# Last state first behind the loop, a dummy product ahead of the logits, an earlier row copy and one bias product, in an audio tower kernel

## The chip, the cores and the metric

One core of one Trainium2 chip runs the whole program in one launch. The metric is the device time of one execution in microseconds; the kernel before takes 491.0 us, the median of three runs (490.4 to 491.26).

## The reference, cut to what matters

The input x is 64 sequences of 256 frames with 256 features. All stages are fp32:

```
h = layernorm(concat(conv over 16-frame blocks, std, max) @ proj + b) * g + b + position   # 64 x 16 rows
h = h + rwkv attention(layernorm(h))            # k, v, r products, a scan over 16 steps, output product Wo
h = h + mixture(layernorm(h))                   # gate logits, softmax, threshold 0.1, 8 experts of 256x256
x = layernorm(h)
y = two-layer LSTM(x)                           # 16 steps, gates of 4 x 256, exp / tanh / sigmoid
h = h + layernorm(gelu(y @ proj_w.T + proj_b) + x) * g + b
h = h + fp4 feed-forward(h)                     # inputs, weights and inner rows rounded in blocks of 16,
                                                # 256 -> 2 x 704, silu(gate) * up, 704 -> 256
```

## The kernel before, in words

There are 1024 rows (16 steps of 64 sequences), in 8 tiles of 128 rows; a tile holds two steps. The middle stages go in two groups of four tiles (g = 0, 1). Each engine has its program written out by hand: the order of calls in its block is the order of its queue, and semaphores are the only tie between engines. An engine that waits holds everything behind it. So a change of order inside one block can put another wait at the head of that engine's queue.

*TensorE (L1481 on).* After the convolution and the attention products come turn_second(0) (8 transposes of the normed rows, L1571), gate_logits(0) (L1596, products of 128x128 by 128x8), expert_groups (L1606; one group is one pair of experts for one tile, 6 fp32r products of 128x512, L1587, in the order high rows by high weights, high by low, low by high; the first low product waits for x_split), turn_gates (L1615, L1618), gate_bias (L1621, L1626) and wo(1) (L1557, products at L1491), which waits for VectorE's quotient. The logits wait for xt2_ready, the copy of the turned rows that ScalarE makes. fp32 products show as two passes in the trace (so x16 is 8 logits products), fp32r products as one. The helper keep_warm (L1483) exists and is called nowhere.

*ScalarE (L604 on)* copies and scales: keep_rows(g) (L689, copy of the turned rows), high_rows(g) (L693, their fp32r high half), scale_pair(m) (L708, L716, two expert outputs by their gates, into six slots that GpSimd's sums free again), weight_magnitudes(p) (L725, L730, for rounding the feed-forward weights), lstm_act, lstm_tanh, keep_state0/1 (L744, L750), last_norm (L786), keep_xq, gate_of (L800), row_magnitudes, inner_magnitudes, gelu. *GpSimd (L376 on)* does root powers (L398), sums of scaled expert outputs (add_scaled, L452), low halves (low_rows, L440), weight products (weights_unit, L460), and in the last stage inner_unit and inner_scaled (L483). *VectorE (L970 on)* does statistics, gates (to L1158), the quotient (L1125), the LSTM's sums (lstm_pre, L1222) and cells (L1227 to L1239), and in the last stage inner_product (L1306), inner_scales, inner_round (L1281, L1282) and residual (L1321).

*The loop.* Layer 1 of the LSTM runs one step behind layer 0. In odd steps TensorE adds a projection(j) (L1736): the bias row enters as two fp32r products of one row (ones times the high half, ones times the low half of the bias, L1745), then four passes of the fp32 product (L1747). Beside the recurrence the finished tiles are normed and rounded, and the weights are rounded and turned. When the loop ends (TensorE at about 411 us), the last state of layer 1 and with it projection(7) is still to come, and rows of tile 6 are half done.

*The last stage.* For each tile j TensorE does gate_up(j, 0) and gate_up(j, 1) (12 and 6 products, L1778), ScalarE gate_of(j), VectorE product and block scales, GpSimd inner_unit(j), ScalarE inner_magnitudes(j), VectorE inner_round(j), GpSimd inner_scaled(j); TensorE turns the rounded rows (turn_hqa, turn_hqb, the latter waiting for res_ready), ScalarE copies them, and TensorE multiplies down (L1811, twelve passes of 256 columns); VectorE adds the residual and a DMA stores the tile.

Of the kernel before, what the change touches and what calls it, by code (L numbers as in the profile page):

```python
# [5 lines left out]
F32 = mybir.dt.float32  # L6
I32 = mybir.dt.int32
F32R = mybir.dt.float32r
BF16 = mybir.dt.bfloat16
ALU = mybir.AluOpType  # L10
# [3 lines left out]
P = 128  # L14
# [28 lines left out]
def program(nc, a, out):  # L43
    with ExitStack() as ctx:
# [79 lines left out]
        wT = sb("wT", [E, GR])  # L124
        ones = sb("ones", [1, P])

        ones_r = sb("ones_r", [1, P], F32R)
        bias_parts = sb("bias_parts", [1, 2, D], F32R)
        h0T = sb("h0T", [P, 2, DC, SEQ])
# [246 lines left out]
        def _(pool):  # L376
# [11 lines left out]
            pool.memset(cst[:], 0.0).then_inc(state_zero, 1)  # L388
            pool.memset(ones[:], 1.0).then_inc(ones_made, 1)
            link(pool.memset(power[:], -0.5))  # L390
# [40 lines left out]

            def low_bias():
                pool.wait_ge(bias_high, 1)
                pool.tensor_tensor(bias_parts[:, 1], rows[0:1, 3, :], bias_parts[:, 0].bitcast(F32), ALU.subtract
                                   ).then_inc(bias_low, 1)

            def low_rows(g):
# [159 lines left out]
            inner_unit(6)  # L597
            inner_scaled(5)
            inner_scaled(6)
            inner_unit(7)  # L600
            inner_scaled(7)

        @block.scalar
        def _(act_e):  # L604
# [54 lines left out]
            def bias_row():  # L659
                e.wait_ge(ones_made, 1)  # L660
                e.activation(ones_r[:], ones[:], ACT.Identity)
                e.wait_ge(vectors_in, 16)
                e.activation(bias_parts[:, 0], rows[0:1, 3, :], ACT.Identity).then_inc(bias_high, 1)

# [193 lines left out]
            scale_pair(12)  # L858
            weight_magnitudes(1)
            scale_pair(13)  # L860
            keep_rows(1)
            scale_pair(14)
            high_rows(1)
# [30 lines left out]
            for t in range(4, T):  # L894
# [26 lines left out]
                if t % 2 and t < T - 1:  # L921
                    gelu((t - 3) // 2)
                    exp_back()

            last_norm(6)
            lstm_act(1, T)
            keep_xq(5)
            lstm_tanh(1, T)
            gate_of(0)
            keep_state1(T - 1)  # L930
            row_magnitudes(6)
            gelu(7)
            inner_magnitudes(0)
            gate_of(1)
            gate_of(2)
# [25 lines left out]
            keep_hqa(5)  # L961
            keep_hqb(5)
            keep_hqa(6)
            inner_magnitudes(7)
            keep_hqb(6)
# [4 lines left out]
        def _(e):  # L970
# [443 lines left out]
            for t in range(4, T):  # L1414
# [16 lines left out]
                if t >= 5 and t % 2:  # L1431
                    rows_unit((t - 5) // 2)
                    rows_round((t - 5) // 2)
            skip_stats(6)
            gained(6)
            final_rows(6)
            lstm_pre(1, T)
            last_scale(6)
            rows_unit(6)
            lstm_step(1, T)  # L1440
            inner_product(0)
            rows_round(6)
            inner_scales(0)
            inner_round(0)
            inner_product(1)
            inner_scales(1)
# [24 lines left out]
            inner_round(5)  # L1471
            inner_product(7)
            inner_round(6)
            residual(4)
            inner_scales(7)
            residual(5)
# [5 lines left out]
        def _(e):  # L1482
# [113 lines left out]
            def gate_logits(g):  # L1596
                e.wait_ge(xt2_ready, g + 1)
                if g == 0:
                    e.wait_ge(exp_ready, 2 * G)
                for i in range(GT):  # L1600
                    j = GT * g + i
                    ins = chain(ps[:, 4, i * E:(i + 1) * E],
                                [(xt[:, cc, j * P:(j + 1) * P], gatew[:, cc]) for cc in range(DC)])
                ins.then_inc(logits_ready, 1)
# [35 lines left out]
            gate_logits(0)  # L1640
            expert_groups(0, 0, 2)
            turn_gates(0)
            gate_bias(0)
            expert_groups(0, 2, 8)
            wo(1)
# [90 lines left out]
            def projection(j):  # L1736
# [6 lines left out]
                dst = ps[:, 6, 0:D]  # L1743
                for part in range(2):
                    e.matmul(dst, ones_r[:], bias_parts[:, part], start=(part == 0), stop=False)  # L1745
                for cc in range(DC):
# [59 lines left out]

            def down(j, part):
                e.wait_ge((hqa_ready, hqb_ready)[part], j + 1)
                for ic in ((0, 1, 2, 3), (4, 5))[part]:
                    w = min(P, INNER - ic * P)  # L1810
                    ins = e.matmul(ps[:, 6 + j % 2, D:2 * D], hqt[j % 2][0:w, ic], wd_t[0:w, ic],  # L1811
                                   start=(ic == 0), stop=(ic == IC - 1))
                if part:
                    ins.then_inc(down_ready, 1)
# [28 lines left out]
            for t in range(4, T):  # L1843
                if t == T // 2:
                    e.wait_ge(xt3_ready, G)
# [58 lines left out]
            turn_hqb(5)  # L1904
            down(5, 0)
            turn_hqa(6)
            down(5, 1)
            down(6, 0)
            turn_hqb(6)
            down(6, 1)  # L1910
            turn_hqa(7)
            turn_hqb(7)
            down(7, 0)
            down(7, 1)
# [52 lines left out]
```

## Time and profile before

| | us |
|---|---|
| median of three runs | 491.0 |
| lowest, highest | 490.4, 491.26 |
| profiled execution | 490.02 |
| its span, first to last instruction | 487.9 |
| TensorE busy (modelled ends) | 452.7 |
| VectorE busy | 375.2 |
| GpSimd busy | 200.1 |
| ScalarE busy | 184.3 |

PE is TensorE, DVE VectorE, ACT ScalarE, POOL GpSimd; L is a line of the kernel. Times count from the first instruction. The page's slices cut the span into 40 equal parts of 12.2 us. A matmul's end is modelled, so it may overlap its successor's start.

### The profile page before, as it was taken

How to read it: one execution, taken by the hardware profiler on the slowest of the kernel's cores; microseconds unless marked ns; L12 is line 12 of the kernel's file. 1: busy time of each engine (PE TensorE's matmuls, PEld its weight loads, DVE VectorE, ACT ScalarE, POOL GpSimd, SP SyncE). 2: the span in 40 equal slices, each digit the busy share in tenths (PEclk: the TensorE clock that was granted, in tenths of full speed). 3: DMA queues.
4: the chain of work that ended last, by engine and by line, in shares of the span. 5: the costliest groups of instructions: out<-in, count | busy, mean ns of one | idle time of the engine just before them, and what ended most of it. 6: DMA issues, size and time to landing. Idle time of an engine off the chain costs nothing.

```text
span 487.9 us, 5630 instructions
## 1 busy us (share of the span) xinstructions
PE 452.7 (93%) x1946; PEld 293.6 (60%) x1946; DVE 375.2 (77%) x692; ACT 184.3 (38%) x382; POOL 200.1 (41%) x196
## 2 busy tenths in 40 slices
PE   4889999999978999899899999999998999699997
PEld 3778888888864445678677323333323333488874
DVE  2569999969898888575389866888888876767882
ACT  1122433232722130343401245565565465444332
POOL 1354556637522331178552224343344412156541
PEclk9999999999999999789799999999999999799999
DMA  8999999744059000001000000000000000000000
GB/s 314 423 421 422 419 425 370 289 173 169 0 221 441 33 1 2 0 0 44 0 1 1 0 2 0 2 0 1 1 1 1 0 0 2 0 1 11 22 23 32
DMA packets 8139, 52.08 MB, mean 107 GB/s; under 512 B 936, under 2 KB 1968, under 8 KB 2992
## 3 DMA queue, kind: packets, MB, share of 16 engines
q1 hardware_dynamic: 8112, 51.74, 26.4%
q8 instruction: 15, 0.25, 0.2%
q14 instruction: 12, 0.10, 0.1%
HBM read 50.69 MB, written 1.05 MB: 106 GB/s over the span
## 4 chain that ended last, share of the span: by engine, by line
PE 41%; DVE 17%; ACT 5%; POOL 4%; issue 2%; DVEq 0%; POOLq 0%; ACTq 0%
PE ps L1491 11%; PE ps L1587 8%; PE ps L1690 7%; PE ps L1778 6%; PE ps L1811 4%; DVE pooled L1229 2%; DVE pooled L1227 2%; ACT pooled L742 2%; DVE cst L1231 1%; DVE hrow L1239 1%; DVE bst L983 1%; DVE attw L1222 1%; POOL rs L398 1%; POOL h L452 1%; DVE arena L1217 1%
## 5 line engine op out<-in xcount | busy, mean ns | idle before, releaser
L1527 PE MATMUL ps<-arena 128*128 128x256 f32 x512 | 114.1, 385 | 9.1 <-DMA arena<-in_x 9.1
L1527 PEld LDWEIGHTS ps<-arena 128*128 128x128 f32 x512 | 98.4, 193 | 23.9 <-DMA arena<-in_x 10.3
L406 POOL TENSOR_TENSOR arena<-arena,pooled 128x2048 f32<-128x2048 f32 x16 | 58.9, 3683 | 64.5 <-DVE pooled L1050 64.5
L1690 PE MATMUL ps<-arena,h0T 128*64 128x512 f32 x248 | 59.3, 601 | 3.5 <-ACT h0T L747 3.5
L648 ACT ACTIVATE arena<-arena 128x2048 f32<-128x2048 f32 x16 | 30.6, 1912 | 84.4 <-POOL arena L406 84.4
L1045 DVE TENSOR_REDUCE pooled<-arena 128x128 f32<-128x2048 f32 x16 | 36.5, 2281 | 19.1 <-DMA arena<-in_xg 19.1
L1491 PE MATMUL ps<-xtp,arena 128*128 128x512 f32 x96 | 41.8, 593 | 0.8 <-ACT xtp L626 0.8
L1587 PE MATMUL ps<-high,x_high_low 128*128 128x512 f32 x128 | 41.1, 434 | 0.0
L1048 DVE TENSOR_REDUCE pooled<-arena 128x128 f32<-128x2048 f32 x16 | 36.5, 2278 | 4.1 <-PE ps L1491 4.1
L1057 DVE TENSOR_REDUCE pooled<-arena 128x128 f32<-128x2048 f32 x16 | 36.4, 2281 | 1.4 <-ACT arena L648 1.4
L397 POOL TENSOR_SCALAR rs<-mv 128x1 f32<-128x1 f32 (+2 forms) x25 | 6.7, 266 | 70.8 <-DVE mv L987 70.8
L1690 PEld LDWEIGHTS ps<-arena,h0T 128*64 128x64 f32 x248 | 15.8, 136 | 32.6 <-issue 22.1
L483 POOL TENSOR_TENSOR arena<-arena 128x704 f32<-128x704 f32 x16 | 23.0, 1440 | 29.1 <-DVE arena L1282 17.1
L1778 PE MATMUL ps<-gu_parts,xq_parts 128*128 128x512 f32 (+1 forms) x144 | 34.7, 391 | 0.0
L1491 PEld LDWEIGHTS ps<-xtp,arena 128*128 128x128 f32 x96 | 18.1, 190 | 22.6 <-issue 22.6
L1690 PE MATMUL ps<-arena 128*64 128x512 f32 x128 | 30.9, 604 | 0.0
L1587 PEld LDWEIGHTS ps<-high,x_high_low 128*128 128x128 f32 x128 | 26.1, 210 | 7.2 <-issue 1.5
L1778 PEld LDWEIGHTS ps<-gu_parts,xq_parts 128*128 128x128 f32 x144 | 26.7, 193 | 6.1 <-issue 1.5
L1690 PE MATMUL ps<-arena,pooled 128*64 128x512 f32 x120 | 28.4, 594 | 1.7 <-ACT pooled L753 1.7
L452 POOL TENSOR_TENSOR h<-h,arena 128x256 f32<-128x256 f32 x32 | 24.4, 764 | 12.7 <-DVE h L1166 9.1
L1222 DVE TENSOR_TENSOR attw<-ps,arena 128x512 f32<-128x512 f32 x32 | 22.0, 687 | 6.3 <-PE ps L1690 5.9
L468 POOL TENSOR_TENSOR arena<-arena 128x304 f32<-128x304 f32 x14 | 10.1, 723 | 39.4 <-DVE arena L1217 39.4
(170 smaller groups left out, 753.6 us busy)
## 6 DMA issues: line engine op xcount, KB each, us to landing
arena<-in_xg SPq DMA_DIRECT2D x16, 1024.0 KB, 15.6
arena<-in_x SPq DMA_DIRECT2D x15, 1024.0 KB, 13.7
arena<-in_lstm_w SPq DMA_DIRECT2D x1, 4096.0 KB, 22.8
arena<-in_convw SPq DMA_DIRECT2D x3, 1024.0 KB, 16.9
arena<-in_experts SPq DMA_DIRECT2D x1, 2048.0 KB, 9.3
arena<-in_w_gu SPq DMA_DIRECT2D x1, 1408.0 KB, 11.6
params<-in_params SPq DMA_DIRECT2D x1, 1038.0 KB, 26.0
arena<-in_convw SPq DMA_DIRECT2D x2, 512.0 KB, 6.1
```

The lines of the kernel that those rows point to most:

```text
L406: pool.tensor_tensor(xg[n % XG], xg[n % XG], bc(mean[:, c % 2, cc * CR + r0:cc * CR + r0 + P].unsqueeze(2), [P, P, BS]), ALU.subtract).the ...
L452: pool.tensor_tensor(h[:, j], h[:, j], scaled[:, n % 6], ALU.add).then_inc(scaled_used, 1)
L648: e.activation(xg[n % XG], xg[n % XG], ACT.Square).then_inc(sq_ready, 1)
L1045: links(e.tensor_reduce(m, xg[n % XG], AX_X, ALU.add), False)
L1048: e.tensor_reduce(comb[:, c % 2, 4 + cc, r0:r0 + P], xg[n % XG], AX_X, ALU.max).then_inc(max_ready, 1)
L1057: e.tensor_reduce(ss[:, c % 2, cc, r0:r0 + P], xg[n % XG], AX_X, ALU.add).then_inc(ss_ready, 1)
L1222: e.tensor_tensor(gat[:, l], ps[:, l], lbias[:, l], ALU.add).then_inc(l_pre[l], 1)
L1491: ins = e.matmul(dst, w, x, start=(i == 0), stop=(i == len(pairs) - 1))
L1527: ins = e.matmul(ps[:, 2 * (c % 2) + o, 0:CR], convw[:, k, cc, o * P:(o + 1) * P], xin[:, k // 4, k % 4, cc], start=(k == 0 and cc == 0), ...
L1587: ins = e.matmul(ps[:, ep], x_parts[a_][:, cc, i * P:(i + 1) * P], experts_parts[b_][:, cc, 2 * ep:2 * ep + 2].rearrange("p e d -> p (e d) ...
L1690: ins = e.matmul(ps[u * SEQ:(u + 1) * SEQ, bank], src[:, cc], lstm_w[:, w, cc, u], start=(start and cc == 0), stop=(stop and cc == DC - 1))
L1778: ins = e.matmul(gu[j % 2][:, 512 * b:512 * b + n], xq_place(j)[:, k, cc], gu_parts[:, w, cc, 512 * b:512 * b + n], start=(k == 0 and i == 0),
```

## The change

It has these parts. (1) TensorE runs one dummy product of 128x512 in fp32 into bank 5 ahead of gate_logits(0), once exp_gates(1) has read that bank and before it waits for the rows; and turn_gates(0) comes behind three expert groups instead of two. (2) ScalarE's weight_magnitudes(1) moves behind scale_pair(13) and keep_rows(1). (3) The two bias parts lie at rows 0 and 32 of one tile, with zeros in ones_r between, so that each projection has one bias product of 33 rows; GpSimd clears and sets the longer ones tile, and low_bias waits for GpSimd's own last root ahead of it and for its own result. (4) Behind the loop VectorE and ScalarE take the last state of layer 1 ahead of the rows of tile 6. (5) At the end TensorE, VectorE, ScalarE and GpSimd take the parts of tiles 5, 6 and 7 in another order, and down(7, 0) is split around turn_hqb(7). (6) The wait for xt3_ready comes one step earlier in the loop.

```diff
--- before.py
+++ after.py
@@ -122,10 +122,10 @@
         lg = sb("lg", [P, 3, GT, E])
         lgs = sb("lgs", [P, 3, GT])
         wT = sb("wT", [E, GR])
-        ones = sb("ones", [1, P])
-
-        ones_r = sb("ones_r", [1, P], F32R)
-        bias_parts = sb("bias_parts", [1, 2, D], F32R)
+        ones = sb("ones", [33, P])
+
+        ones_r = sb("ones_r", [33, P], F32R)
+        bias_parts = sb("bias_parts", [33, D], F32R)
         h0T = sb("h0T", [P, 2, DC, SEQ])
         hrow = sb("hrow", [P, 2, P])
         cst = sb("cst", [P, 2, DC * SEQ])
@@ -386,7 +386,11 @@
                                pattern=[[-1, P]], channel_multiplier=1).then_inc(ident_made, 1)
             pool.memset(xtp[:, :, 0:SEQ], 0.0).then_inc(pads_made, 1)
             pool.memset(cst[:], 0.0).then_inc(state_zero, 1)
-            pool.memset(ones[:], 1.0).then_inc(ones_made, 1)
+            link(pool.memset(ones[:], 0.0))
+            pool.memset(ones[0:1], 1.0).then_inc(ones_made, 1)
+            pool.wait_ge(ones_made, 1)
+            pool.memset(ones[32:33], 1.0).then_inc(ones_made, 1)
+            pool.wait_ge(ones_made, 2)
             link(pool.memset(power[:], -0.5))
             roots = [0]
 
@@ -430,9 +434,11 @@
                                    ).then_inc(experts_split, 1)
 
             def low_bias():
+                pool.wait_ge(root_ready, roots[0])
                 pool.wait_ge(bias_high, 1)
-                pool.tensor_tensor(bias_parts[:, 1], rows[0:1, 3, :], bias_parts[:, 0].bitcast(F32), ALU.subtract
+                pool.tensor_tensor(bias_parts[32:33], rows[32:33, 3, :], bias_parts[32:33].bitcast(F32), ALU.subtract
                                    ).then_inc(bias_low, 1)
+                pool.wait_ge(bias_low, 1)
 
             def low_rows(g):
 
@@ -596,8 +602,8 @@
             inner_scaled(4)
             inner_unit(6)
             inner_scaled(5)
+            inner_unit(7)
             inner_scaled(6)
-            inner_unit(7)
             inner_scaled(7)
 
         @block.scalar
@@ -657,10 +663,10 @@
             e.wait_ge(act_chain, 1)
             e.activation(ewu[:, 0, :], ewu[:, 0, :], ACT.Exp, scale=-1.0).then_inc(decay_exp, 1)
             def bias_row():
-                e.wait_ge(ones_made, 1)
+                e.wait_ge(ones_made, 2)
                 e.activation(ones_r[:], ones[:], ACT.Identity)
                 e.wait_ge(vectors_in, 16)
-                e.activation(bias_parts[:, 0], rows[0:1, 3, :], ACT.Identity).then_inc(bias_high, 1)
+                e.activation(bias_parts[:], rows[0:33, 3, :], ACT.Identity).then_inc(bias_high, 1)
 
             def exp_keys(g):
                 e.wait_ge(kvr_ready, 3 * g + 1)
@@ -856,9 +862,9 @@
                 scale_pair(m)
             weight_magnitudes(0)
             scale_pair(12)
-            weight_magnitudes(1)
             scale_pair(13)
             keep_rows(1)
+            weight_magnitudes(1)
             scale_pair(14)
             high_rows(1)
             scale_pair(15)
@@ -922,16 +928,16 @@
                     gelu((t - 3) // 2)
                     exp_back()
 
+            lstm_act(1, T)
+            lstm_tanh(1, T)
+            keep_xq(5)
+            keep_state1(T - 1)
+            gate_of(0)
             last_norm(6)
-            lstm_act(1, T)
-            keep_xq(5)
-            lstm_tanh(1, T)
-            gate_of(0)
-            keep_state1(T - 1)
+            gelu(7)
             row_magnitudes(6)
-            gelu(7)
+            gate_of(1)
             inner_magnitudes(0)
-            gate_of(1)
             gate_of(2)
             inner_magnitudes(1)
             keep_hqb(0)
@@ -960,8 +966,8 @@
             inner_magnitudes(6)
             keep_hqa(5)
             keep_hqb(5)
+            inner_magnitudes(7)
             keep_hqa(6)
-            inner_magnitudes(7)
             keep_hqb(6)
             keep_hqa(7)
             keep_hqb(7)
@@ -1431,18 +1437,18 @@
                 if t >= 5 and t % 2:
                     rows_unit((t - 5) // 2)
                     rows_round((t - 5) // 2)
+            lstm_pre(1, T)
             skip_stats(6)
             gained(6)
+            lstm_step(1, T)
             final_rows(6)
-            lstm_pre(1, T)
             last_scale(6)
+            inner_product(0)
             rows_unit(6)
-            lstm_step(1, T)
-            inner_product(0)
+            inner_scales(0)
             rows_round(6)
-            inner_scales(0)
+            inner_product(1)
             inner_round(0)
-            inner_product(1)
             inner_scales(1)
             inner_product(2)
             inner_scales(2)
@@ -1470,9 +1476,9 @@
             residual(3)
             inner_round(5)
             inner_product(7)
+            inner_scales(7)
+            residual(4)
             inner_round(6)
-            residual(4)
-            inner_scales(7)
             residual(5)
             inner_round(7)
             residual(6)
@@ -1594,9 +1600,10 @@
                 turn_group(g, xt2_turned)
 
             def gate_logits(g):
-                e.wait_ge(xt2_ready, g + 1)
                 if g == 0:
                     e.wait_ge(exp_ready, 2 * G)
+                    keep_warm(1, 5)
+                e.wait_ge(xt2_ready, g + 1)
                 for i in range(GT):
                     j = GT * g + i
                     ins = chain(ps[:, 4, i * E:(i + 1) * E],
@@ -1638,10 +1645,10 @@
             mixed(1, 2)
             turn_second(0)
             gate_logits(0)
-            expert_groups(0, 0, 2)
+            expert_groups(0, 0, 3)
             turn_gates(0)
             gate_bias(0)
-            expert_groups(0, 2, 8)
+            expert_groups(0, 3, 8)
             wo(1)
             expert_groups(0, 8, 14)
             turn_second(1)
@@ -1741,8 +1748,7 @@
                 if j:
                     e.wait_ge(gelu_ready, j)
                 dst = ps[:, 6, 0:D]
-                for part in range(2):
-                    e.matmul(dst, ones_r[:], bias_parts[:, part], start=(part == 0), stop=False)
+                e.matmul(dst, ones_r[:], bias_parts[:], start=True, stop=False)
                 for cc in range(DC):
                     ins = e.matmul(dst, yt[:, cc, j * P:(j + 1) * P], lprojw[:, cc],
                                    start=False, stop=(cc == DC - 1))
@@ -1804,9 +1810,9 @@
                     ins = e.transpose(ps[0:w, 7 - j % 2, (ic - 4) * P:(ic - 3) * P], ff[:, j % 3, ic * P:ic * P + w], ident[:])
                 ins.then_inc(hqb_turned, 1)
 
-            def down(j, part):
+            def down(j, part, first=0, last=4):
                 e.wait_ge((hqa_ready, hqb_ready)[part], j + 1)
-                for ic in ((0, 1, 2, 3), (4, 5))[part]:
+                for ic in (range(first, last), (4, 5))[part]:
                     w = min(P, INNER - ic * P)
                     ins = e.matmul(ps[:, 6 + j % 2, D:2 * D], hqt[j % 2][0:w, ic], wd_t[0:w, ic],
                                    start=(ic == 0), stop=(ic == IC - 1))
@@ -1841,7 +1847,7 @@
             projection(0)
             turn_state0(3)
             for t in range(4, T):
-                if t == T // 2:
+                if t == T // 2 - 1:
                     e.wait_ge(xt3_ready, G)
                 recurrent0(t)
                 turn_state1(t - 2)
@@ -1903,14 +1909,15 @@
             turn_hqa(5)
             turn_hqb(5)
             down(5, 0)
+            down(5, 1)
             turn_hqa(6)
-            down(5, 1)
+            turn_hqb(6)
             down(6, 0)
-            turn_hqb(6)
+            turn_hqa(7)
             down(6, 1)
-            turn_hqa(7)
+            down(7, 0, 0, 2)
             turn_hqb(7)
-            down(7, 0)
+            down(7, 0, 2, 4)
             down(7, 1)
```

## Rows read from the trace of the kernel before

**Rows 1.** The page: busy time of the engines, and the clock in 40 slices.

```profile
PE 452.7 (93%) x1946; PEld 293.6 (60%) x1946; DVE 375.2 (77%) x692; ACT 184.3 (38%) x382; POOL 200.1 (41%) x196
...
PEclk9999999999999999789799999999999999799999
```

**Rows 2.** Windows: start:end, length, busy of each engine, granted clock, DMA.

```profile
198.35:205.20 6.85, 6.85 (x22) 5.11 (x21) 5.13 (x15) 0.23 (x1) 2.09 (x1) 0.50 0.00 0
...
235.90:242.70 6.80, 6.80 (x24) 6.12 (x25) 2.60 (x13) 2.63 (x6) 2.35 (x1) 0.50 0.00 0
406.60:410.00 3.40, 2.51 (x14) 1.64 (x12) 2.15 (x7) 1.84 (x6) 0.00 (x0) 1.00 0.00 0
420.20:427.00 6.80, 4.68 (x11) 3.52 (x12) 5.54 (x13) 3.34 (x7) 0.34 (x1) 0.50 0.00 0
427.00:487.90 60.90, 56.52 (x271) 44.21 (x269) 40.73 (x65) 21.61 (x38) 29.06 (x26) 1.00 0.05 18
```

**Rows 3.** The chain of waits, 196 to 262 us: start, us, what.

```profile
196.00 0.92 ACT arena L691
...
199.32 5.32 PE ps L1587 x12
204.64 0.78 PE ps L1618 x4
...
206.08 1.99 PE ps L1626 x8
...
218.17 3.47 PE ps L1491 x16
...
239.39 5.87 PE ps L1587 x18
...
249.01 12.71 PE ps L1587 x54
```

**Rows 4.** Timeline by engine, 196 to 239 us: start, us, what, idle before.

```profile
196.97 2.35 PE L1491 MATMUL ps<-params,arena 128*128 128x8 f32 x16 [1.16 <-ACT arena L691]
...
198.08 2.36 POOL L440 TENSOR_TENSOR x_high_low<-arena,x_high_low 128x1024 fp32r<-128x1024 f32 x1 [5.19 <-ACT x_high_low L698]
...
202.51 0.19 DVE L1158 TENSOR_TENSOR lg<-lg,lgs 128x32 f32<-128x32 f32 x1
...
216.01 1.54 DVE L1125 TENSOR_TENSOR arena<-arena 128x1024 f32<-128x1024 f32 x1
...
230.26 2.48 POOL L452 TENSOR_TENSOR h<-h,arena 128x256 f32<-128x256 f32 x3
232.71 0.71 POOL L460 TENSOR_TENSOR arena<-arena 128x304 f32<-128x304 f32 x1
...
234.75 1.03 ACT L691 ACTIVATE arena<-ps 128x1024 f32<-128x1024 f32 x1
...
235.83 3.34 PE L1491 MATMUL ps<-params,arena 128*128 128x8 f32 x15 [2.15 <-ACT arena L691]
```

**Rows 5.** The chain of waits, from 407 us to the end.

```profile
407.32 0.43 PE ps L1745 x2
...
425.58 11.00 PE ps L1778 x48
...
467.68 1.29 PE ps L1778 x6
...
482.24 3.07 PE ps L1811 x12
```

**Rows 6.** Timeline of TensorE and VectorE behind the loop and at the end.

```profile
411.84 1.89 PE L1690 MATMUL ps<-arena,pooled 128*64 128x512 f32 x8
...
417.35 0.69 DVE L1222 TENSOR_TENSOR attw<-ps,arena 128x512 f32<-128x512 f32 x1
...
421.95 0.47 PE L1734 MATMUL ps<-ident,hrow 128*128 128x128 f32 x1 [3.97 <-DVE hrow L1239]
...
477.06 0.43 DVE L1321 TENSOR_TENSOR pooled<-ps,h 128x256 f32<-128x256 f32 x1 [2.25 <-PE ps L1811]
```

## The prediction

> **What bounds the kernel now.** I read the page's slices first. TensorE is busy nearly everywhere, and its granted clock is full but for four slices of forty [rows 1]. The windows show where it is at the lower level, 1.2 GHz: 6.85 us from 198.4, 6.8 us from 235.9 and 6.8 us from 420.2 [rows 2], with a shorter stretch in the slice behind the first. Three parts matter.
>
> *Middle, 196 to 262 us.* The chain of waits runs on TensorE: the thin products of the gate logits, expert products, the turned gates, the gate bias, more expert products, the output projection wo(1) at 218.17 [rows 3]. An expert group is 6 products; at 2.4 GHz nine groups take 12.71 us, 1.41 each, and in the low stretch two take 5.32 us [rows 3]. Beside it VectorE ends the gates at 202.70 and, behind the gate bias, the quotient that wo(1) waits for at 217.55: only 0.6 us lies under wo(1) [rows 4].
>
> *The recurrent loop, to about 411 us.* The chain hops between VectorE, ScalarE and GpSimd; a projection's two bias products, 0.43 us, show in it at 407.32 [rows 5], and one more pair early in the loop, at the first projection.
>
> *Behind the loop.* TensorE has the last state's sums at 413.73, but VectorE takes them at 417.35, after row 6's statistics. TensorE then stands 3.97 us, from 417.98, until the state is there [rows 6]. From 425.58 to 468.97 the chain is TensorE alone [rows 5], while VectorE is busy 40.73 of the 60.90 us behind 427 [rows 2].
>
> **Against which time.** The profiled execution took 490.02 us (487.9 span, 2.1 around it), 1.0 below the median of 491.0. I sum against 490.0 and add 1.0.
>
> **Dummy product and turned gates.** The dummy is a 128x512 product in fp32. TensorE stands 1.16 us until the row copy is there [rows 4]; the dummy may begin when exp_gates(1) ends, at 196.00 [rows 3]. That product stands in no row I show; by the gate bias, whose 8 halves of 256 columns take 1.99 us [rows 3], it costs four times 0.25, 1.0 us; by the 512 columns of an inner product, 1.29 us for six passes [rows 5], twice two passes, 0.86. I take 0.86 plus 0.2 of weight load: it ends at 197.1, so the logits come 0.1 late (between 0 and 0.3). If the clock holds, they end at 199.35, four products run to 200.3 and then wait for the low half of the rows, which GpSimd ends at 200.44 [rows 4]: a wait that the slow clock hid. Three groups end at 200.5 + 0.47 + 2.8 = 203.75, after the gates (202.70), so the third group covers the wait for them. They are turned by 204.35; the bias follows 0.66 later, as now [rows 3], at 205.0 instead of 206.08: 1.05 earlier. VectorE keeps its 9.5 us from there to the quotient's end, so wo(1) starts at 216.55 instead of 218.17: **1.6 earlier**. TensorE has only five groups left, 7.0 us, and stands 2.6 us ahead of wo(1); the shorter low stretch there is worth nothing, VectorE is late next.
>
> A rule against this: the Trainium skill, "TensorE: Matmul & The Clock Gate", Part 4, says that transposes do not count as busy work for the gate as products do. By it the eight transposes ahead of the dummy do nothing, and the clock may fall at 198.4 all the same. The trace has one near case: between 406.6 and 410.0 six transposes, one projection and stops of 0.9 us together passed at 1.00 [rows 2]. I go by that row; the other outcome is the third rival.
>
> **Row copy ahead of the weight magnitudes.** keep_rows(1) starts at 234.75 because ScalarE waits for GpSimd's weight product (to 233.42) and then scales pair 13 [rows 4]. In the new order pair 13 needs only the second of the three sums that begin at 230.26 (a third of 2.48 us each: 231.9) [rows 4]. With all 1.6 earlier it is scaled by 230.8 and the copy made by 231.9, before TensorE ends group 15 (235.83 - 2.15 = 233.68 now, 232.1 then). The stop of 2.15 us ahead of the thin products [rows 4] is gone: logits(1) run 232.1 to 234.4. Queued behind on ScalarE: the magnitudes, pair 14 (it needs one more sum, itself behind the weight product) to 233.1, high_rows(1), as long as the copy, to 234.2; then GpSimd's low rows with 2.36 [rows 4] end at 236.65. So the experts run four products and wait 1.4 us. Thin products, four dense ones, a stop: that is nearest to what stood before the fall at 235.9, and I take it that **the clock falls there again**. The last two products of the first group end at 237.6, the next two groups at 243.1, against 245.26 now [rows 3]: the rest shifts by **2.1 us**. VectorE begins the second gates 5 us earlier and then waits for TensorE; the magnitudes' reader on VectorE comes behind those gates and loses nothing.
>
> **Bias as one product.** One of 33 rows takes the place of two of one row (0.215 each) [rows 5], with one weight load fewer. A 33-row product of 256 columns is not in the trace; the bounds are the 1-row one, 0.215, and a 128-row fp32 pass of 256 columns, 3.07/12 = 0.256 [rows 5]. I take 0.215, the same type. Eight projections save 1.7 us of TensorE, but only the two pairs in the chain count: **0.4** in the loop (0.35 at 0.256); that behind the loop is in the tail's sum. The rest costs nothing: GpSimd's extra memsets lie ahead of its first work, when data is still being loaded; low_bias's waits delay experts_low(0) by some 0.1, covered because experts_low(2) waits for VectorE; ScalarE's copies are as long per row; xt3_ready, asked for one step earlier, is long met. Were GpSimd's cover gone, it would be 0.1.
>
> **Last state first.** lstm_pre(1,16) can start at 413.8. ScalarE's gates go at 414.5, GpSimd's root for row 6 meanwhile; skip_stats and gained fit between. From the sums' start to the state it takes 4.5 us now (417.35 to some 421.9 [rows 6]), with row 6's norm on ScalarE and its block scales on VectorE between; without these I estimate 3.4, so 417.2 (418.3 at the bound of 4.5). TensorE ends gate_up(0,1) only at 417.98 [rows 6]. So it is turned at 418.0 instead of 421.95 and copied by 418.6; projection(7), 0.215 + 4 x 0.256, ends at 419.9: 5.6 earlier than 425.58. With no stop the low stretch at 420.2 does not come; the 48 products then take 48 x 0.215 = 10.3 instead of 11.00 [rows 5], another 0.7. What is moved back (last norm, rounding of row 6) has its user, turn_xq(6), some 15 us later. VectorE is next: its first inner product comes only some 2.7 earlier, behind last_scale(6), its third round some 4.7, and it makes up the rest in its waits for TensorE. Of 6.3 I count **6.0** at the end of gate_up(7,1).
>
> **The end's order.** From 468.97 to the last product's end, 485.31, it takes 16.3 us [rows 5]. inner_scales(7) ahead of residual(4) and inner_round(6) lets GpSimd start inner_unit(7) some 2.5 us earlier, but inner_round(7) still queues behind residual(5), which waits 2.25 us for down(5,1), to 477.06 [rows 6]; down(5,1) ahead of turn_hqa(6) brings that 0.6 forward. down(7) now puts two of its products, four passes of 0.256 [rows 5], ahead of turn_hqb(7), which waits for residual(6) meanwhile. I take **0.5**; bounds: 1.0 lost (those passes hold turn_hqb(7), all else equal) and 2.5 gained.
>
> Sum: 2.1 + 0.4 + 6.0 + 0.5 = 9.0. 490.0 - 9.0 = 481.0; as a median 482.0.
>
> **Rivals.**
> *Both falls in the middle go.* The second and third group then end at 240.1, and the middle gives 5.0: 491.0 - 11.9 = 479.1. For: the stop is 1.4 us, not 2.15, with four products ahead. Against: the thin products remain. Chance 0.22.
> *VectorE bounds the tail.* It stays at 4.7 instead of 6.5: 491.0 - 7.2 = 483.8. For: it is at 77% of the span [rows 1], and GpSimd's products slow its own where they overlap. Against: 20 us idle behind 427 [rows 2]. Chance 0.17.
> *The dummy does not hold the clock.* The third group then delays the turned gates: 18 products end at 206.3 instead of 12 at 204.64, wo(1) comes 0.9 late, the early row copy gives back 1.9, the middle gives 1.0: 491.0 - 7.9 = 483.1. For: the thin products follow as before. Chance 0.13. The skill's rule above would make this the outcome.
> *TensorE at half clock through the tail.* Place: the seam behind the loop, where a stop for the state's copy and the 33-row product stand. Price: 0.5 us for each microsecond low. It decides from 18 us of low clock beyond the 6.8 there now, which cancels 9.0; 24 us would give 494.0. Against: the longest fall seen is 6.85 us, and all behind 427 ran at 1.00 [rows 2]. Chance 0.03.
>
> **How the numbers follow.** The forecast has 0.45, within 1.2 us either way by its unknown costs. The range takes in the first three rivals with over 1 us at either end: 478.0 to 485.3. All but the last are faster by over 0.2% (1.0 us, about what a measurement tells from no change); with a margin for a cause not named: 0.94 faster, 0.02 same, 0.04 slower.
>
> **What would show it.** Right: clock 1.00 from 194 to 235; the quotient's end ahead of wo(1) with TensorE idle some 2.6 us; logits(1) at once behind group 15, and a low stretch from about 236; the 33-row product at 0.215; no stop of TensorE behind gate_up(0,1) and no low stretch near 420. Wrong: a low stretch ahead of 205, a stop at the last state, VectorE without idle time in the tail, or under 5 us gained behind the loop.

## The result, and the profile of the changed kernel

The changed kernel takes 484.83 us (median of 4 runs, 483.3 to 486.47), beside 491.13 us for the kernel before (4 runs, 490.4 to 492.08). The ratio is 0.9887, 95% interval 0.9855 to 0.9919, so about 5.5 us are gone (4.0 to 7.1), where 9.0 were forecast; 484.83 is above the forecast of 482.0 and above the second rival's 483.8, within the range of 478.0 to 485.3. The profiled execution took 485.68 us, 483.6 of it span.

First the page of the changed kernel, the lines that answer to [rows 1].

```profile
PE 450.0 (93%) x1940; PEld 289.4 (60%) x1940; DVE 381.6 (79%) x692; ACT 184.4 (38%) x382; POOL 201.2 (42%) x198
...
PEclk9999999999998999999899999999999999999998
```

The clock still falls, but at other places. The windows tell where (start:end, length, busy of each engine, granted clock, DMA), to be read against [rows 2].

```profile
148.40:151.85 3.45, 2.88 (x4) 1.36 (x5) 3.18 (x13) 0.43 (x2) 1.64 (x2) 0.51 1.19 507
198.20:235.80 37.60, 33.79 (x165) 26.91 (x164) 21.65 (x34) 17.40 (x37) 24.87 (x31) 1.00 0.04 14
237.20:244.00 6.80, 5.54 (x14) 4.32 (x14) 6.02 (x17) 0.23 (x1) 2.67 (x3) 0.50 0.00 0
244.00:472.60 228.60, 215.85 (x986) 109.85 (x984) 186.56 (x447) 107.76 (x274) 88.73 (x117) 1.00 0.01 4
472.70:476.10 3.40, 3.40 (x9) 2.54 (x10) 0.14 (x1) 0.09 (x1) 1.38 (x1) 0.50 0.00 0
...
418.58:463.10 44.52, 43.37 (x211) 35.01 (x210) 39.33 (x64) 19.11 (x33) 24.09 (x22) 1.00 0.04 13
```

From 198.2 to 235.8 the clock is full, where it had been at 1.2 GHz for 6.85 us; it falls at 237.2 for 6.8 us, and the fall at 420 is gone. There are two new, short ones, at 148.4 and at 472.7, which no step of the prediction has. The kernel before had one more short one, at 208.6, and that is gone too. The last line is read further down.

Next the timeline of the changed kernel (start, us, engine, line, operation, tiles, idle before and what ended it), three parts in one: the middle, the seam behind the loop, the tail.

```profile
197.28 1.12 PE L1493 MATMUL ps<-params,ident 128*128 128x512 f32 x2 [0.24 <-ACT arena L683]
198.24 1.90 PE L1497 MATMUL ps<-params,arena 128*128 128x8 f32 x16
...
201.73 1.19 PE L1593 MATMUL ps<-high,x_high_low 128*128 128x512 f32 x4 [0.56 <-POOL x_high_low L446]
...
205.07 0.60 PE L1625 MATMUL ps<-ident,lg 128*8 128x128 f32 x4
...
217.90 3.72 PE L1497 MATMUL ps<-attw,arena 128*128 128x256 f32 x16 [2.41 <-DVE arena L1131]
...
233.73 1.95 PE L1497 MATMUL ps<-params,arena 128*128 128x8 f32 x16
...
412.88 0.69 DVE L1228 TENSOR_TENSOR attw<-ps,arena 128x512 f32<-128x512 f32 x1 [1.23 <-PE ps L1697]
...
415.50 1.52 PE L1784 MATMUL ps<-gu_parts,xq_parts 128*128 128x512 f32 x6
...
415.88 0.29 DVE L1245 TENSOR_TENSOR hrow<-pooled 128x128 f32<-128x128 f32 x1 [0.24 <-ACT pooled L748]
...
416.85 0.27 PE L1741 MATMUL ps<-ident,hrow 128*128 128x128 f32 x1
...
417.49 0.38 PE L1751 MATMUL ps<-bias_parts,ones_r 33*128 33x256 f32 x1 [0.37 <-ACT pooled L759]
...
418.58 10.63 PE L1784 MATMUL ps<-gu_parts,xq_parts 128*128 128x512 f32 x48
...
435.27 2.92 POOL L489 TENSOR_TENSOR arena<-arena 128x704 f32<-128x704 f32 x2 [0.58 <-DVE arena L1288]
...
439.04 0.89 DVE L1287 SCALAR_TENSOR_TENSOR arena<-arena 128x704 f32<-128x704 bf16 x1 [0.96 <-ACT arena L828]
...
451.90 0.44 PE L1767 MATMUL ps<-ident,xn 128*128 128x128 f32 x2 [1.08 <-POOL xn L489]
...
466.76 2.02 DVE L1287 SCALAR_TENSOR_TENSOR arena<-arena 128x704 f32<-128x704 bf16 x1
```

**Middle.** The first line is the dummy product: 1.12 us, 0.96 to the next start. The thin logits follow at once, the experts wait 0.56 for the low rows, and wo(1) is there with TensorE 2.41 idle ahead of it. logits(1) starts at 233.73 with no stop, where there were 2.15 [rows 4]. **Seam.** VectorE takes the last state's sums at 412.88 and has the state at 416.17; TensorE turns it at 416.85, as soon as its inner products are out, where it had stood 3.97 [rows 6]. **Tail.** VectorE, at 439.04, waits for ScalarE, which waits for GpSimd, and TensorE itself waits 1.08 for GpSimd at 451.90. In the kernel before TensorE has no such stop between 425.0 and 468.8.

The last window above reaches from the start of the 48 inner products behind projection(7) to the end of gate_up(7,1). The window of the kernel before over the same work is

```profile
425.00:468.80 43.80, 43.80 (x211) 35.76 (x210) 33.57 (x55) 17.03 (x30) 23.86 (x22) 0.98 0.04 13
```

In the changed kernel the same 211 products take 0.43 less, at the full clock, but 1.15 us of idle time has come in, with VectorE at 39.33 of 44.52 us (33.57 of 43.80 before).

The prediction's sum, cut at four milestones of the two profiles (start of the first gate logits; last expert product; end of gate_up(7,1); end of the last product). Ends are modelled, so a milestone is good to 0.1 us:

| stretch | before | after | change | predicted |
|---|---|---|---|---|
| start to logits(0) | 197.0 | 198.2 | +1.3 | +0.1 |
| logits(0) to last expert product | 71.5 | 69.5 | -2.0 | -2.2 |
| to the end of gate_up(7,1) | 200.4 | 195.4 | -5.0 | -6.4 |
| to the last product's end | 16.4 | 17.8 | +1.4 | -0.5 |
| sum | | | -4.3 | -9.0 |

The first and the last line are the two new low stretches, and a question for the experiments. All experiments but one are timed beside the kernel before, which took 489.8 to 489.9 us there (median of 11 to 22 runs).

### The profile page after: what moved, and what is told of

It reads as the page before. It is cut to its first block, busy times and chain, and to the rows that moved or that the text cites. A ratio compares the mean times of both kernels' runs of the same rounds, so it can differ in the third digit from the quotient of the medians.

```text
span 483.6 us, 5622 instructions
## 1 busy us (share of the span) xinstructions
PE 450.0 (93%) x1940; PEld 289.4 (60%) x1940; DVE 381.6 (79%) x692; ACT 184.4 (38%) x382; POOL 201.2 (42%) x198
## 4 chain that ended last, share of the span: by engine, by line
PE 31%; DVE 25%; POOL 6%; ACT 6%; issue 2%; DVEq 0%; ACTq 0%; POOLq 0%
PE ps L1497 10%; PE ps L1697 8%; PE ps L1593 6%; PE ps L1817 2%; DVE pooled L1233 2%; DVE pooled L1235 2%; ACT pooled L748 2%; DVE attw L1228 1%; DVE cst L1237 1%; DVE arena L1127 1%; DVE bst L989 1%; DVE hrow L1245 1%; POOL arena L489 1%; DVE arena L1287 1%; PE ps L1784 1%
## 5 line engine op out<-in xcount | busy, mean ns | idle before, releaser
L1497 PE MATMUL ps<-xtp,arena 128*128 128x512 f32 x96 | 43.2, 609 | 0.8 <-ACT xtp L632 0.8
L1593 PE MATMUL ps<-high,x_high_low 128*128 128x512 f32 x128 | 39.3, 418 | 2.2 <-POOL x_high_low L446 1.8
L1593 PEld LDWEIGHTS ps<-high,x_high_low 128*128 128x128 f32 x128 | 24.6, 199 | 9.8 <-POOL x_high_low L446 2.7
L1817 PE MATMUL ps<-arena,pooled 128*128 128x256 f32 (+1 forms) x96 | 26.3, 411 | 0.5 <-ACT pooled L834 0.5
```

The lines of the kernel that those rows point to most:

```text
L1497: ins = e.matmul(dst, w, x, start=(i == 0), stop=(i == len(pairs) - 1))
L1593: ins = e.matmul(ps[:, ep], x_parts[a_][:, cc, i * P:(i + 1) * P], experts_parts[b_][:, cc, 2 * ep:2 * ep + 2].rearrange("p e d -> p (e d) ...
```

## Experiments

**Which part brings what.** a1 is the changed kernel with the old order behind the loop on ScalarE and VectorE (ScalarE's lines are shown, cut; VectorE's change in the same way):

```diff
-lstm_act(1, T); lstm_tanh(1, T); keep_xq(5); keep_state1(T - 1); gate_of(0); last_norm(6); ...
+last_norm(6); lstm_act(1, T); keep_xq(5); lstm_tanh(1, T); gate_of(0); keep_state1(T - 1); ...
```

> The changed kernel with the old order of VectorE and ScalarE behind the loop (row 6 ahead of the last state); all else stays changed. If the state-first order is the main gain (4.8 us between the loop and the last inner sum in the profile after), this is 4 to 5 us slower than the changed kernel, about 489, and TensorE stops again for some 3.9 us behind gate_up(0,1), with a low clock behind it. Rival, that the gain comes from the middle and the tail only fills up waits: at most 1.5 us slower, about 486.

a2 is the kernel before with that one part of the change (the same lines, the other way).

> The kernel before with only the new order of VectorE and ScalarE behind the loop. If the gains add up: 4.5 to 5 us faster than before, about 486.3, with no low clock near 420 and the end of gate_up(7,1) 4.8 earlier against the loop's end. My forecast's own size for it was 5.6 to 6. Rival (the gain needs the earlier middle too): under 2 us.

a1 took 488.99 us, ratio 0.9969 (0.9947 to 0.9992): 1.5 us. a2 took 485.44, ratio 0.9915 (0.9888 to 0.9941): 4.2 us. Together 5.7, beside the 5.5 of the whole: the parts add up as far as intervals of some 1.2 us either way can tell, and the last state carries about three quarters. The timeline of a1 has the old stop again:

```profile
419.97 0.33 PE L1741 MATMUL ps<-ident,hrow 128*128 128x128 f32 x1 [3.96 <-DVE hrow L1245]
```

From the last expert product to the start of the 48 inner products it takes 156.6 us before, 156.0 in a1, 150.9 in the changed kernel. So 5.7 are gained here, and 5.1 of them by the state. The next stretch, to the end of gate_up(7,1), takes 43.8 before, 43.4 in a1 and 44.4 to 44.5 in the changed kernel: about 1.0 of what was won is given back, by the state's coming first.

**Who gives it back.** The theory: with the sums' wait gone, the round trip VectorE (round), GpSimd (product), ScalarE (magnitudes), VectorE bounds the tail, not VectorE's amount of work. inner_unit(2) is queued on GpSimd behind inner_scaled(1), which nobody needs yet (the x2 at 435.27 above), and rows_scaled(7), for which TensorE waits at 451.90, behind inner_scaled(3). These two are on GpSimd in the changed kernel

```profile
449.88 1.39 POOL L489 TENSOR_TENSOR arena<-arena 128x704 f32<-128x704 f32 x1 [4.67 <-DVE arena L1288]
451.23 0.62 POOL L489 TENSOR_TENSOR xn<-xn,arena 128x256 f32<-128x256 f32 x1
```

so GpSimd stands idle for 4.67 us ahead of inner_scaled(3), while VectorE has the rows for rows_scaled(7) rounded at 447.96. b3 moves each one place up and adds no work:

```diff
 inverse_root(7, 1)
-inner_scaled(1)
 inner_unit(2)
+inner_scaled(1)
...
-inner_scaled(3)
 rows_scaled(7)
+inner_scaled(3)
```

> The changed kernel with two calls moved on GpSimd: inner_unit(2) ahead of inner_scaled(1), and rows_scaled(7) ahead of inner_scaled(3). Theory: in the tail the chain VectorE round, GpSimd product, ScalarE magnitudes, VectorE round bounds, not TensorE, whose stop of 1.08 us ahead of turn_xq(7) at 451.9 and VectorE's of 1.0 us at 438 to 439 come from it. Then this is 0.7 to 1.2 us faster from the 18th inner product to the last. Rival (VectorE's own work bounds, or TensorE's): under 0.3 us.

b3 took 482.98 us, ratio 0.9855 (0.9823 to 0.9886), and the stretch takes 43.6 instead of 44.5. In its timeline VectorE's stop and TensorE's are gone:

```profile
438.80 0.42 DVE L1327 TENSOR_TENSOR pooled<-ps,h 128x256 f32<-128x256 f32 x1
439.14 0.94 DVE L1287 SCALAR_TENSOR_TENSOR arena<-arena 128x704 f32<-128x704 bf16 x1
...
452.02 0.38 PE L1767 MATMUL ps<-ident,xn 128*128 128x128 f32 x2
```

The other two kernels with these moves (b5, c4 below) have 43.5 and 43.6; the nine with the new order behind the loop and without the moves have 44.3 to 44.5. So GpSimd's order costs 0.9 us, and VectorE's amount of work, which is the same in b3, is not what sets the pace. The three kernels with the moves have both, and none separates them. By the rows above the second may be enough alone, as VectorE's wait at 439.04 is not new (it is 2.3 us in the kernel before and in a1): rows_scaled(7) would be done at some 448.6 (an estimate, 447.96 + 0.62), ahead of 450.82, when TensorE begins to wait for it.

**The dummy product and the early copy.** a3 is the changed kernel without the dummy, a4 that with the weight magnitudes ahead of the copy again:

```diff
-keep_warm(1, 5)
```

```diff
-scale_pair(13); keep_rows(1); weight_magnitudes(1)
+weight_magnitudes(1); scale_pair(13); keep_rows(1)
```

> The changed kernel without the dummy product; the gates are still turned behind three expert groups. If the dummy holds the clock, without it the clock falls at some 198 to 200 and the third group delays the turned gates: wo(1) starts 2.0 to 2.7 us later than in the changed kernel and the whole is 1.5 to 2.5 us slower, about 487. Rival (the clock would stay up without it, or the quotient hides it): within 0.5 us of the changed kernel.

> The changed kernel with weight_magnitudes(1) ahead of scale_pair(13) and keep_rows(1) again. If the early row copy is what moves the second logits, they start 1 to 2 us later and TensorE stops 2 us ahead of them; the rest is 0.7 to 1.5 us slower because the clock falls there in both. Rival (low rows, not the copy, set the pace): within 0.4 us.

a3 took 485.2 us, ratio 0.9908 (0.9875 to 0.9941); a4 took 484.78, ratio 0.9892 (0.9853 to 0.993). Neither can be told from the changed kernel. a4's timeline shows the stop back:

```profile
234.30 2.02 PE L1497 MATMUL ps<-params,arena 128*128 128x8 f32 x15 [2.16 <-ACT arena L697]
```

and logits(0) to the last expert product takes 70.5 in it, against 69.5 (69.5 and 69.6 in a1 and b0, where the clock held and fell at the same places of this stretch): the early copy is worth 1.0 in the profiles. Without the dummy, a3's windows show what had not been foreseen:

```profile
194.00:207.80 13.80, 11.39 (x60) 8.53 (x59) 9.07 (x24) 6.21 (x11) 2.37 (x1) 1.00 0.00 0
207.90:211.30 3.40, 3.40 (x10) 2.62 (x9) 3.40 (x2) 0.95 (x2) 2.44 (x4) 0.50 0.00 0
```

The clock stayed full without the dummy in this execution, with the stop of 1.25 us ahead of the logits, and fell later, at 207.9, where TensorE's idle time ahead of wo(1) takes it up (0.84 us are left of it). Logits(0) to the last expert product takes 69.2, against 69.5 with the dummy. So this run shows the dummy worth nothing, in an execution in which the clock did not need it. In the times neither loss that was expected shows, 1.5 to 2.5 us without the dummy and 0.7 to 1.5 with the late copy; a4's interval is wide enough to hide its own.

**Is the profile one of many?** b0 is the changed kernel once more, timed again.

> The changed kernel itself once more, beside the three that follow: about 484.8. It gives their base, and another profile of where the clock falls. If falls at 148 and near 473 are chance of the execution, they are gone or elsewhere here; if the change causes them, they stand again.

It took 486.15 us, ratio 0.9914 (0.9885 to 0.9944), 4.2 us: the same as the first result within the intervals, at its lower side. Its profile has the falls at 149.1, 237.9 and 473.4 again. But over all fourteen profiles, whose code up to 190 us differs little, the fall near 148 comes in three (this one, the changed kernel's and c2's), and in these three logits(0) starts at 198.2 to 198.8, in the other eleven at 196.4 to 197.3. The fall near 473 comes in two; the end then takes 17.8 us, without it 16.1 to 16.4 with TensorE's and VectorE's orders both old or both new. In the ten runs of the changed kernel the granted clock goes with the time: the two at 0.978 are the slowest, 486.47 and 486.86, and the two at 0.989 took 483.98 and 484.37. With the dummy the clock fell between 198 and 201 in 4 of 11 profiles, without it in 2 of 3. Where it falls there with the dummy, the middle is longer: c1, c2 and c3 (below), with the changed kernel's own middle and short falls at 199.0 to 200.9 and 209.2 to 211.1, take 70.1 to 70.3 from logits(0) to the last expert product, and b3, with the same middle, takes 72.3, with a fall at 200.7 and one at

```profile
217.72:221.10 3.38, 3.16 (x8) 2.53 (x9) 0.17 (x1) 0.95 (x2) 2.92 (x4) 0.50 0.00 0
```

a2, with the middle of the kernel before and two short falls, takes 70.8, against 71.5.

**More dummies.** b4 adds two products of the same kind to the changed kernel, one in mixed(0, 0), ahead of its wait for the turned rows, and one ahead of the second group's wait for the low rows; b5 is b4 with b3's moves; c4 is b5 with the second of the two ahead of logits(1) instead:

```diff
 e.wait_ge(conv_used, 2 * CH)
+keep_warm(1, 0)
...
+if g:
+    keep_warm(1, 5)
 e.wait_ge(x_split, g + 1)
```

```diff
+if g:
+    keep_warm(1, 5)
 e.wait_ge(xt2_ready, g + 1)
```

> The changed kernel with two more dummy products, where TensorE stands anyway: one ahead of the first mixed product (at 147.6), one in the wait for the low half of the second group's rows (at 237.2). Theory: the fall near 236 costs about 2.9 us and goes with the dummy, so the second turned gates come some 3 us earlier after the second logits, 1.5 to 3 us faster in all. Rival (one product is too little to hold it, or VectorE takes over): under 0.5 us.

> Both edits together, GpSimd's two moves and the two more dummies: if they are independent, 2.5 to 4 us faster than the changed kernel, about 481.5.

> The changed kernel with GpSimd's two moves, a dummy ahead of the first mixed product, and one ahead of the second logits in place of the one in the wait for the low rows. Theory: a dense product between group 15 and the thin products holds the clock where the dummy behind them only halved the low stretch (6.8 to 3.4 us); the second turned gates then come 8.0 to 8.5 us behind the second logits instead of 9.0, and the whole is 0.5 to 1.5 us faster than all edits of the last call together, about 480.3. Rival (its 0.86 us delays the logits and VectorE behind them, and nothing is gained): 481 to 482.

b4 took 481.91 us, ratio 0.9843 (0.9811 to 0.9875); b5 481.22, 0.9817 (0.9791 to 0.9842); c4 481.09, 0.9815 (0.9783 to 0.9847). These are the best versions, some 3 to 5 us below the changed kernel. b4's two dummies were added together, and no run separates them; with the first, the fall near 148 is in none of three profiles, without it in three of eleven. The low stretch near 235 was expected to go in b4; it is 3.4 us long, half of what it was, as b4's windows show:

```profile
235.30:238.70 3.40, 3.40 (x8) 1.88 (x7) 2.84 (x9) 0.23 (x1) 1.35 (x1) 0.50 0.00 0
238.70:470.00 231.30, 218.52 (x997) 112.03 (x996) 190.07 (x454) 108.01 (x274) 90.70 (x120) 1.00 0.01 4
```

and in c4 it is gone, the only one of the fourteen profiles in which it is:

```profile
207.70:211.00 3.30, 3.30 (x10) 2.52 (x9) 3.30 (x2) 0.95 (x2) 2.20 (x4) 0.50 0.00 0
211.10:470.00 258.90, 244.28 (x1117) 132.64 (x1116) 205.13 (x481) 121.34 (x303) 115.29 (x148) 1.00 0.02 6
```

logits(0) to the last expert product takes 67.9 in b4 and b5 and 67.5 in c4, against 69.5. c4's timeline tells why the whole of the low stretch was not worth more: its dummy goes where TensorE has work, and the experts then stop for the low rows. The clock held as expected there, but 481.09 is the rival's time (481 to 482) and not the 480.3 expected: no gain over b5 can be told.

```profile
231.99 1.02 PE L1493 MATMUL ps<-params,ident 128*128 128x512 f32 x2
232.85 1.85 PE L1497 MATMUL ps<-params,arena 128*128 128x8 f32 x16
...
237.00 1.19 PE L1594 MATMUL ps<-high,x_high_low 128*128 128x512 f32 x4 [1.26 <-POOL x_high_low L446]
```

**The bias product.** c1 gives the 33-row product twice, so that the bias is added twice; it is there for its time alone, and was timed once.

```diff
-e.matmul(dst, ones_r[:], bias_parts[:], start=True, stop=False)
+for part in range(2):
+    e.matmul(dst, ones_r[:], bias_parts[:], start=(part == 0), stop=False)
```

> The changed kernel with the 33-row bias product issued twice in each projection, so that the bias is added twice; only its time is wanted. My forecast took 0.215 us for one product and as much saved by dropping one. In the changed kernel the start of the bias product and the start of the next product lie 0.31 us apart, in the kernel before the pair's and the next 0.43. If the weight loads around it set the pace, two of 33 rows take 0.43 to 0.45 again, 0.12 to 0.14 more than one; rival (0.215 each by their columns): 0.31 + 0.215 = 0.52.

It took 483.59 us. The chain of waits of the changed kernel has the single product as

```profile
406.48 0.31 PE ps L1751
406.79 1.06 PE ps L1753 x4
```

and that of c1 the pair as

```profile
406.14 0.43 PE ps L1752 x2
406.57 1.06 PE ps L1754 x4
```

Two products of 33 rows take 0.43, as two of one row did [rows 5]; one takes not half of that but 0.31. The second of the pair adds 0.12, and that is what the edit saves for each projection. a2 bears it out: with pairs, its seam from the last expert product to the start of the 48 takes 0.3 longer than the changed kernel's (151.2 against 150.9), for two pairs in the loop and one behind it.

**The end's order.** c2 gives the changed kernel the old order of the end on all four engines, c3 the old one on VectorE, ScalarE and GpSimd, so that TensorE alone has the new one. For TensorE the old order is:

```diff
-down(5, 1); turn_hqa(6); turn_hqb(6); down(6, 0); turn_hqa(7); down(6, 1); down(7, 0, 0, 2); turn_hqb(7); down(7, 0, 2, 4)
+turn_hqa(6); down(5, 1); down(6, 0); turn_hqb(6); down(6, 1); turn_hqa(7); turn_hqb(7); down(7, 0)
```

> The changed kernel with the old order of tiles 5 to 7 at the end on all four engines. My forecast gave the new end 0.5 us; the profiles show 16.4 us from the last inner sum to the last product in the old order and 16.2 in the new where the clock holds, 17.8 where it falls near 473. Theory: the end order is worth 0.2 and the fall is chance: within 0.8 us of the changed kernel, 16.4 from the last inner sum. Rival (the new order brings the fall): 0.8 to 1.6 faster than the changed kernel, and its runs less spread.

> The changed kernel with the old end order on VectorE, ScalarE and GpSimd, and the new one on TensorE. In the changed kernel GpSimd's inner_unit(7) overlaps VectorE's inner_round(6), whose first step takes 2.0 instead of 0.9 us. If that and the later round of tile 6 eat what the earlier block scales give, this is as fast as the changed kernel or 0.2 to 0.8 us faster; rival (the order on the three engines is what gains): 0.5 to 1.5 slower.

c2 took 484.47 us, ratio 0.987 (0.9838 to 0.9902), not to be told from the changed kernel; c3 487.85, ratio 0.9953 (0.9918 to 0.9988). From the end of gate_up(7,1) to the last product it takes 16.4 before, in a2 and in c2, and 16.1 or 16.2 in the eight profiles with the whole new order and no fall near 473: the new order is worth 0.2 or 0.3. On TensorE alone it loses 1.5 (17.9), and c3's timeline shows where:

```profile
475.62 0.66 PE L1799 MATMUL ps<-ident,arena 128*128 128x128 f32 x4 [2.00 <-POOL arena L489]
```

TensorE asks for row 7's first turned half ahead of down(6,1), while GpSimd, still in its old order, has not made the product that it reads. The end thus explains 1.5 of the 3.4 us that c3 takes above c2, and the rest stays open. By the stretch this is the rival's outcome (0.5 to 1.5 slower) and not the expected one (as fast or faster); the whole time is slower than either.

## Why the prediction was too high in its gain

**Middle (2.1 of the 9.0).** The mechanism was right in each piece that the profile of the changed kernel can show: the full clock to 235, the wait for the low rows (0.56), the idle time ahead of wo(1) (2.41 for 2.6), no stop ahead of logits(1), the wait for the low rows of the second group, and the clock's fall behind it, at 237.2 for "about 236". 2.0 came for 2.2, in an execution in which the clock held: luck in part. In the changed kernel's profile the clock held behind the eight transposes and the dummy; in c1's and c3's it fell at 199.0 behind the same work, and c1 to c3 gain 1.2 to 1.4 against the kernel before, near the 1.0 of the third rival. The clock held there in seven of the eleven profiles with the dummy. The Trainium skill, "TensorE: Matmul & The Clock Gate", Part 4, has transposes count less as busy work than products; these profiles bear out neither that rule nor its contrary, as the same transposes stand ahead of both outcomes. In the times the dummy's worth cannot be told from nothing (a3).

**Loop's bias (0.4).** The failed step is "I take 0.215, the same type": half a pair's time was taken for the time of one. It is 0.31 and saves 0.12 at each projection, 0.24 for the two in the chain. The upper bound given, 0.256, was too low as well.

**Last state first (6.0).** The seam came as forecast: 5.7 from the last expert product to the start of the 48 products, for 6.0 with the loop's bias, and no fall of the clock at 420. The failed step is "it makes up the rest in its waits for TensorE". VectorE did make up most of it: its waits for TensorE in this stretch shrank from 4.1 to 1.7 us, and that for ScalarE's magnitudes from 2.3 to 1.0. What the step leaves out is GpSimd's queue between the two, whose order had been harmless while TensorE was 5.7 us later: TensorE now waits 1.08 us for rows_scaled(7), which stands behind inner_scaled(3), where it had not waited at all. The 48 products took 10.63 for 10.3 foreseen. To the end of gate_up(7,1) 5.0 came for 6.4; the state alone gives 4.0 (changed kernel against a1) to 4.9 (a2 against the kernel before). With the end's order that is 4.2 to 5.1, nearer to the second rival (4.7) than to the forecast (6.5 for both), but not by its mechanism: it had VectorE's amount of work as the bound, and b3 wins 0.9 with the same work in another order on GpSimd.

**The end's order (0.5).** 0.2, inside its bounds, by c2 and the eight profiles without the fall. All four engines have to be moved together for it (c3).

**What is left.** The terms as they came are 2.0 + 5.0 + 0.2 = 7.2 us. The profiled execution shows 4.3, since the fall at 148 costs it 1.3 at the start and that at 473 another 1.6; the times show 5.5 and, in b0, 4.2. 7.2 is just outside the interval of the first (4.0 to 7.1) and well outside that of the second (2.7 to 5.6). That both profiles of this kernel have these two falls, and of the twelve others only c2 has one of them, may be chance or may be this order of work: no edit told them apart, and this stays open. Part of it may be the middle, whose 2.0 is from one of the better executions. Of the 3.5 us between 9.0 and 5.5, then, 1.8 are the steps above, and 1.7 are not settled.

## What to carry to other kernels

When a long wait is taken out of one engine's path, go along the queues of the others from that point on and ask, for each pair of neighbours, which one is asked for first now: an order that cost nothing behind the wait can give back a fifth of the gain, and moving two instructions brings most of it home. Cost a single small product by a row in which it stands alone between other shapes, not by half of a pair. And where the clock falls several times in an execution, compare a change by stretches of work between milestones over several profiles, as the falls alone move a whole time by more than most edits do.

## What the hardware showed beyond that

The places of the clock's falls vary from one execution to the next with nearly the same work ahead of them: within fourteen profiles a fall came near 148 in three, at 198 to 201 in six, at 207 to 212 in eight, at 218 in one, near 235 in thirteen, near 473 in two. Two of them followed edits each time. That at 420 is there in the kernel before and in a1, with the stop of 4 us, and in no other. That near 235 lasts 6.8 us in the eleven profiles without more dummies, 3.4 in b4 and b5, and is gone in c4. A dummy product in a TensorE that would stand idle anyway costs nothing that can be measured (logits(0) starts at 196.4 to 196.7 with b4's first additional one). A GpSimd product slows some passes of VectorE beside it and not others: a rounding pass over 128x704 takes 0.89 us alone (439.04 in the timeline of the changed kernel) and 2.02 at 466.76, with GpSimd's product at 466.64 to 468.03 beside it, but the reduction over 128x704 at 440.90 takes 0.89 beside GpSimd's product of 440.94, as it does alone at 459.23.
